# The plan counts the copy of a chunk's values; the combinations of the last batch start at other steps

### Which function is being tuned?

```python
xn = layernorm(x)
q, k, v = split(xn @ w_qkv + b_qkv)              # 16 heads of 16
p = softmax(where(j >= i, q @ k.T / 4, -inf))
s = (p @ v) @ w_out + b_out
h = relu(s0 * [xn, -xn] @ (+-k0)) * 2             # 512 -> 1024
h = relu(s1 * h @ (+-k1)) * 2                     # 1024 -> 1024
g = silu(s2 * h @ (+-k2))                         # 1024 -> 256
out = x + s * g
```

### What was edited?

The plan keeps `copied`, the time at which ScalarE's copy of a finished chunk's values is done, and lets no product start before it; it sends out pending reciprocals and gates ahead of a network's third layer. The last five combinations start at steps -14, 7, 17, 28 and 37 of the last group (before: 0, 12, 20, 28, 35), with other gaps between their events. The last one's spread no longer waits for its bias, as its gated bias goes into `v_in` and not into `inv`, and its projection stands behind all values and behind `last_sums`. The reciprocal of the last sums goes into `z`.

```diff
--- before.py
+++ after.py
@@ -558,9 +558,10 @@
 
 
 COMBINE = (("fetch", 0), ("fetch_heads", 0), ("bias", 2), ("invert", 3), ("spread", 5), ("scale", 7), ("project", 10))
-COMBINE_LATE = (("fetch", 0), ("fetch_heads", 0), ("bias", 1), ("invert", 2), ("spread", 3), ("scale", 4),
-                ("project", 6))
-COMBINE_LAST = COMBINE_LATE[:-1] + (("project", 5),)
+COMBINE_LATE = (("fetch", 0), ("fetch_heads", 0), ("bias", 2), ("invert", 2), ("spread", 4), ("scale", 6),
+                ("project", 8))
+
+COMBINE_LAST = (("fetch", 0), ("fetch_heads", 0), ("invert", 1), ("spread", 2), ("bias", 2), ("scale", 4))
 
 
 def side_events():
@@ -580,9 +581,9 @@
             out.append((n * STEPS + at, 3.5, what, n, c))
     chunks = [(n * STEPS + 11, n - NG, COMBINE) for n in range(NG, GROUPS - 1)]
     base = (GROUPS - 1) * STEPS
-    chunks += [(base, NCHUNK - CPB - 1, COMBINE), (base + 12, NCHUNK - 1, COMBINE_LATE),
-               (base + 20, NCHUNK - 2, COMBINE_LATE), (base + 28, NCHUNK - 3, COMBINE_LATE),
-               (base + 35, NCHUNK - 4, COMBINE_LAST)]
+    chunks += [(base - 14, NCHUNK - CPB - 1, COMBINE), (base + 7, NCHUNK - 1, COMBINE_LATE),
+               (base + 17, NCHUNK - 2, COMBINE_LATE), (base + 28, NCHUNK - 3, COMBINE_LATE),
+               (base + 37, NCHUNK - 4, COMBINE_LAST)]
     for e, (t, i, stages) in enumerate(chunks):
         for n, (what, gap) in enumerate(stages):
             if what in ("bias", "scale", "project"):
@@ -591,6 +592,7 @@
                 out.append((t + gap, 3.7 + 0.001 * n, what, e, i))
 
     out += [(base + 34, 3.9, "last_weights"), (TOTAL + PV_LAG, 1.0, "last_sums")]
+    out += [(TOTAL + PV_LAG, 1.5 + 0.1 * half, "project", len(chunks) - 1, chunks[-1][1], half) for half in range(2)]
     return out + [(TOTAL + PV_LAG, 2.0 + half, "last_project", half) for half in range(2)]
 
 
@@ -629,6 +631,8 @@
         self.probs_at, self.rows_at = {}, {}
         self.turns = []
 
+        self.copied = 0.0
+
     def emit(self, what, *args):
         self.out.append((what, *args))
         return len(self.out) - 1
@@ -742,7 +746,7 @@
 
     def products_from(self):
         t = self.products
-        return self.probs_at[t] if t < self.scores // 2 else float("inf")
+        return max(self.probs_at[t], self.copied) if t < self.scores // 2 else float("inf")
 
     def take_scores(self):
         t, pair = divmod(self.scores, 2)
@@ -784,7 +788,7 @@
         self.products += 1
         if stop:
             self.emit("out", g, c)
-            self.clock["ACT"] = max(self.clock["ACT"], self.clock["PE"] + self.SEEN) + 0.5
+            self.copied = self.reads("ACT", self.clock["PE"], self.EXP, CHUNK)
             self.later(self.step() + 1, 0.0, "keep", g, c)
 
     def take_network(self, count):
@@ -795,6 +799,12 @@
                 self.end_span()
                 self.emit("load_x" if q == 0 else "split_x", k + 1)
                 self.clock["POOL"] += 0.0 if q == 0 else 1.9
+            if kind == "L2":
+
+                self.end_span()
+                for event in [e for e in self.side if e[2] in ("recip", "gate")]:
+                    self.side.remove(event)
+                    self.emit(*event[2:])
             self.take(("F", self.use), "f")
         bank = self.banks["F", self.use][0]
         count = min(count, total - self.done)
@@ -965,9 +975,12 @@
 
         gated_bias = inv[:].rearrange("p k n -> p (k n)").rearrange("p (t h) -> p t h", h=H)
 
+        last_gated_bias = v_in[:].rearrange("p c t w -> p (c t w)").rearrange("p (t h) -> p t h", h=H)
+
         LAST_HEADS = (NG - 1) * GH
         LAST_ROWS = LAST_HEADS * HD - P
         sum_of, wo_last = xf[:, 0, 0:P], xf[:, 1, 0:H]
+        last_inv = z[:].rearrange("p t h -> p (t h)")
 
         bv_wide = heads_T[:, :, 0:P]
         ps = pb("ps", [P, BANKS, CHUNK])
@@ -1010,6 +1023,9 @@
         def chunk_of(c):
             return CPB - 1 - c
 
+        def gated_of(e):
+            return gated_bias if e < NCHUNK - 1 else last_gated_bias
+
         def gate_of(e, half):
 
             return gt[:] if e == NCHUNK - 1 and half == 1 else gate[:, half * FPU:(half + 1) * FPU]
@@ -1109,7 +1125,8 @@
                 elif what == "spread":
                     e, i = arg
                     sp.wait_ge(inv_stored, (e + 1) * DMA)
-                    sp.wait_ge(bias_done, 2 * (e + 1))
+                    if e < NCHUNK - 1:
+                        sp.wait_ge(bias_done, 2 * (e + 1))
                     src = scratch.inv[i].rearrange("(k h) n -> h k n", k=KH)
                     for h in range(PER):
                         n = KH if e < NCHUNK - 1 or PER + h < LAST_HEADS else 1
@@ -1225,10 +1242,10 @@
                     pool.wait_ge(bias_added, 1)
                     if e == NCHUNK - 1 and half == 1:
                         pool.wait_ge(gate_done, PIECES)
-                    pool.tensor_tensor(gated_bias[:, rows], gate_of(e, half), bo[:].unsqueeze(1).to_broadcast([P, FPU, H]),
+                    pool.tensor_tensor(gated_of(e)[:, rows], gate_of(e, half), bo[:].unsqueeze(1).to_broadcast([P, FPU, H]),
                                        ALU.mult).then_inc(gated, 1)
                     pool.wait_ge(gated, 2 * e + half + 1)
-                    pool.tensor_tensor(xs[:, rows], xs[:, rows], gated_bias[:, rows], ALU.add).then_inc(bias_done, 1)
+                    pool.tensor_tensor(xs[:, rows], xs[:, rows], gated_of(e)[:, rows], ALU.add).then_inc(bias_done, 1)
                 elif what == "scale":
                     e, i, k = arg
                     n = P if e < NCHUNK - 1 or k == 0 else LAST_ROWS
@@ -1477,27 +1494,29 @@
                     dve.wait_ge(bias_done, 2 * (e + 1))
 
                     dve.wait_ge(scaled, KH * (e + 1))
-                    dve.tensor_tensor(gated_bias[:, rows], src, gate_of(e, half), ALU.mult).then_inc(ring_read, 1)
+                    dve.tensor_tensor(gated_of(e)[:, rows], src, gate_of(e, half), ALU.mult).then_inc(ring_read, 1)
                     dve.wait_ge(ring_read, uses)
-                    dve.tensor_tensor(xs[:, rows], xs[:, rows], gated_bias[:, rows], ALU.add).then_inc(y_ready, 1)
+                    dve.tensor_tensor(xs[:, rows], xs[:, rows], gated_of(e)[:, rows], ALU.add).then_inc(y_ready, 1)
                 elif what == "last_sums":
                     src = ps[:, banks[place, 0][0]]
+
+                    dve.wait_ge(gate_done, PIECES)
                     for half in range(2):
                         cols = slice(half * PIECE, (half + 1) * PIECE)
                         dve.wait_ge(last_summed, 2)
-                        dve.reciprocal(heads_T[:, 0, cols], src[:, cols]).then_inc(last_inverted, 1)
+                        dve.reciprocal(last_inv[:, cols], src[:, cols]).then_inc(last_inverted, 1)
                         dve.wait_ge(last_inverted, half + 1)
-                        dve.tensor_tensor(sums_T[:, cols], sums_T[:, cols], heads_T[:, 0, cols], ALU.mult
+                        dve.tensor_tensor(sums_T[:, cols], sums_T[:, cols], last_inv[:, cols], ALU.mult
                                           ).then_inc(last_scaled, 1)
                 elif what == "last_project":
                     half, = arg
                     rows = slice(half * FPU, (half + 1) * FPU)
                     src = ps[:, banks[place, 0][0]].rearrange("p (t h) -> p t h", h=H)
                     dve.wait_ge(last_projected, half + 1)
-                    dve.tensor_tensor(gated_bias[:, rows], src, gate_of(NCHUNK - 1, half), ALU.mult).then_inc(last_gated, 1)
+                    dve.tensor_tensor(last_gated_bias[:, rows], src, gate_of(NCHUNK - 1, half), ALU.mult).then_inc(last_gated, 1)
                     dve.wait_ge(last_gated, half + 1)
                     dve.wait_ge(y_ready, 2 * NCHUNK)
-                    dve.tensor_tensor(xs[:, rows], xs[:, rows], gated_bias[:, rows], ALU.add).then_inc(y_ready, 1)
+                    dve.tensor_tensor(xs[:, rows], xs[:, rows], last_gated_bias[:, rows], ALU.add).then_inc(y_ready, 1)
 
 
 def build(nc, a, out):
```

### Where does the old version spend its time?

How to read it: one execution, slowest core, us unless ns; L and a number is a source line. 1 busy time by engine, 2 the same in 40 slices (tenths; PEclk the granted TensorE clock), 3 DMA queues, 4 the chain that set the end, 5 groups by cost and what they waited for, 6 DMA issues and landing times.

```text
span 2473.9 us, 50994 instructions
## 1 busy us (share of the span) xinstructions
PE 2368.8 (96%) x17616; PEld 1491.4 (60%) x17616; DVE 1801.0 (73%) x4516; ACT 1529.0 (62%) x3135; POOL 910.8 (37%) x1080
## 2 busy tenths in 40 slices
PE   7999999999999999999999999999999999999885
PEld 6786655565556666656656666655666665666542
DVE  7767777777878777777777777777777777777622
ACT  5654566666666665666666665666666666666552
POOL 1004333233334344442435343442435343443432
PEclk9999999999999999999999999999999999999986
DMA  8993111110212112121312122121312121121321
GB/s 307 355 335 87 31 39 50 30 53 25 53 32 81 46 42 80 47 76 38 90 40 75 43 53 73 44 76 38 90 43 72 43 81 51 38 75 46 96 86 53
DMA packets 157805, 192.67 MB, mean 78 GB/s; under 512 B 65276, under 2 KB 102076, under 8 KB 157560
## 3 DMA queue, kind: packets, MB, share of 16 engines
q1 hardware_dynamic: 156600, 189.41, 25.1%
q10 hardware_dynamic: 960, 0.00, 0.0%
HBM read 112.13 MB, written 76.14 MB: 76 GB/s over the span
## 4 chain that ended last, share of the span: by engine, by line
PE 88%; DMA 4%; DVE 2%; ACT 2%; issue 2%; POOL 1%; SPq 1%; POOLq 0%; ACTq 0%; DVEq 0%
PE b_ps L1325 21%; PE b_pv_ps L1303 21%; PE b_ps L1283 15%; PE b_ps L1271 15%; PE b_ps L1329 5%; PE b_ps L1322 5%; PE b_ps L1348 3%; DMA a_xs<-L_attn_x 2%; ACT b_probs L1383 2%; PE a_qk_ps L290 1%; DVE a_stats L396 1%; DVE a_qk_parts L434 1%; PE a_v_ps L300 1%; DMA b_xs<-L_attn_x 1%; PE b_ps L1291 0%
## 5 line engine op out<-in xcount | busy, mean ns | idle before, releaser
L1383 ACT ACTIVATE b_probs<-b_ps 128x512 f32<-128x512 f32 (+3 forms) x2560 | 1187.0, 538 | 673.3 <-PE b_ps L1271 658.4
L1438 DVE TENSOR_REDUCE b_part_max<-b_ps 128x1 f32<-128x512 f32 x1536 | 964.2, 682 | 286.9 <-PE b_ps L1283 280.9
L1303 PE MATMUL b_pv_ps<-b_probs,k_vst 128*32 128x512 f32 (+3 forms) x5120 | 584.9, 542 | 48.6 <-ACT b_probs L1383 32.8
L1435 DVE CUSTOM_DVE_ANT_0 b_ps<-b_ps,k_mask 128x512 f32<-128x512 f32 (+3 forms) x1024 | 476.8, 520 | 210.2 <-PE b_ps L1283 208.0
L1325 PE MATMUL b_ps<-b_u_hi,k_w 128*128 128x256 f32 x2048 | 541.8, 300 | 0.1
L1271 PE MATMUL b_ps<-k_qst,k_kst 50*128 50x512 f32 (+3 forms) x2560 | 509.0, 413 | 3.3 <-DVE b_part_max L1435 2.5
L1325 PE MATMUL b_ps<-b_u_lo,k_w 128*128 128x256 f32 x2048 | 502.4, 281 | 0.0
L1283 PE MATMUL b_ps<-k_kst,k_qst 48*128 48x512 f32 (+3 forms) x2560 | 491.4, 409 | 3.4 <-DVE b_part_max L1438 0.9
L1325 PEld LDWEIGHTS b_ps<-b_u_hi,k_w 128*128 128x128 f32 x2048 | 390.6, 191 | 84.8 <-issue 79.7
L1205 POOL CAST b_u_hi<-b_u 128x512 fp32r<-128x512 f32 x256 | 156.8, 612 | 707.0 <-ACT b_u L1411 706.7
L1283 PEld LDWEIGHTS b_ps<-k_kst,k_qst 48*128 48x128 f32 x2560 | 235.4, 186 | 278.9 <-issue 146.1
(11 more groups left out here) (101 smaller groups left out, 1852.9 us busy)
## 6 DMA issues: line engine op xcount, KB each, us to landing
qk_parts<-a_qk_parts SPq DMA_DIRECT2D x64, 512.0 KB, 4.0
k_kst<-qk_parts SPq DMA_DIRECT2D x384, 64.0 KB, 2.3
k_qst<-qk_parts SPq DMA_DIRECT2D x384, 64.0 KB, 2.3
a_xs<-L_attn_x SPq DMA_DIRECT2D x16, 512.0 KB, 5.8
xn_T<-a_xT SPq DMA_DIRECT2D x16, 512.0 KB, 5.5
v_plain<-a_v_out SPq DMA_DIRECT2D x16, 512.0 KB, 5.4
k_xf<-xn_T SPq DMA_DIRECT2D x32, 256.0 KB, 3.6
b_v_in<-v_plain SPq DMA_DIRECT2D x64, 128.0 KB, 2.6
```

Of the source, the lines that this page charges most:

```text
L1303: mm = pe.matmul(pv_ps[h * VW:(h + 1) * VW, 0:cols], vst[:, kb // TT, kb % TT, h, :], probs[:, s % P_SLOTS, h, 0:cols], start=start, stop= ...
L1383: act.activation(probs[:, s % P_SLOTS, h, 0:cols], ps[:, banks[place, half][0], 0:cols], ACT.Exp, scale=HD ** -0.5).then_inc(exp_done, 1)
L1435: dve.tensor_tensor_reduce(src, src, mask[:, 0:CHUNK - k0 % CHUNK], 1.0, -3.0e38, ALU.add, ALU.max, dst).then_inc(ring_read, 1)
L1438: dve.tensor_reduce(dst, src, AX_X, ALU.max).then_inc(ring_read, 1)
```

### How long did it take before?

| | |
|---|---|
| time, median of 3 | 2479.2 us (2477.48 to 2480.41) |
| profiled execution: its time, its span | 2475.66 us, 2473.9 us |
| TensorE matmuls | 2368.8 us busy, 96% of the span |
| VectorE | 1801.0 us, 73% |
| ScalarE | 1529.0 us, 62% |
| GpSimd | 910.8 us, 37% |
| chain that ended last | 88% TensorE, 4% DMA, 2% VectorE, 2% ScalarE |

### Did it help?

Change in run time: -1.5%.

The changed kernel takes 2438.66 us (median of 4, 2437.0 to 2443.64) against 2478.34 us of the kernel before on the same chip, a ratio of 0.9846 with a 95% interval of 0.9824 to 0.9868. In a later comparison it took 2438.67 us against 2482.12 us, a ratio of 0.9825 (0.9803 to 0.9847).

A forecast was written before the change was run, and what follows sets the result against it. TensorE was taken to bound the kernel, busy in 2368.8 of 2473.9 us, so only its waits could return: 22 us (last batch) + 17 us (body) = 39 us, giving 2440 us, range 2424 to 2460.

The forecast's parts named there:

- The body: 17 TensorE waits of values for ScalarE, 26.8 us in all: 17 us returned, mode changes and reshuffled order keeping part.
- The last batch: TensorE's waits in the last batch for scaled heads (19.3 us) and causal masks (14.3 us): 22 us gained.
- The waits that it wanted gone: Last batch: the mask waits (14.3 us) and the first projection waits (about 14 us) should go.
- what remains: 15 us: Last batch: 15 us subtracted for what the last chain (TensorE idle about 10 us) and late projections keep.
- the spread that no longer waits for its bias: Last combination's serial chain: its spread skips the wait for the bias, which cuts some 4 us.
- the inversion hidden behind the last projection: End of kernel: the last projection (9.2 us) covers VectorE's inversion of the last sums, a wait of 2.4 us.
- a balance broken in 640 steps: New order loses over 1 us at each of 64 chunk ends, last chain gives nothing back: 2500 us; slower 0.03.

### Why was the prediction right, and where its sizes were off?

The main cause of the gain is that the plan now keeps the next chunk's first product behind ScalarE's copy of the finished chunk's values. With that part alone (and the reciprocals and gates sent out ahead, which without it leave the list of events as it was) the kernel took 2450.68 us against 2481.41 us of the kernel before beside it, 30.7 us of the 40 to 43 that the whole change brought. With that part taken out of the changed kernel it took 2453.27 us (and the same instructions 2462.24 us in a second set of runs) against 2438.67. The last batch's changes are the smaller part: on top of the copy's they brought 12.0 us.

- **The body.** The prediction put 26.8 us of waits for ScalarE down to that copy and took 17 us as returned, the rest lost to changes between kinds of work and a reshuffled order. The mechanism was right: with the plan's hold taken out again, the 19 waits between 218 and 2240 us came back at 29.2 us, and each of these products starts 0.1 us after a copy's end. The loss was real, too. TensorE's idle time there fell by 24.1 us, from 32.6 to 8.5, but its busy time, counted at full clock, rose by 12.5 us over the whole kernel, with 2067 changes of work in place of 2010, 53 of the 57 more ahead of the last group. In the profiles of the three kernels without the hold it is 2331.8 to 2335.5 us, in the five with it 2347.3 to 2350.7. What the prediction left out of this part is the clock, which at times fell to half behind such a wait: one program, whose instructions stand in the same order, took 2450.85 us at a mean granted clock of 0.988 and 2470.49 us at 0.978, and in two profiles of that order the same wait of 1.7 us at 1228 us was followed by half the clock in one and by full clock in the other, a difference of 3.4 us. The time lost at half clock in the body sums to 13.7, 20.5 and 34.1 us in the three profiles without the hold and to 0 to 6.8 us in the five with it. So the body returned, in the traces, 24.1 us of idle time and 6.9 of clock less 12.5 of more work, 18.5 us, and 22.5 us by the second profile of the changed kernel (23.9 and 13.7 less 15.1): the 17 us were slightly small. How the 30.7 us divide among the three was not isolated by a run.
- **The last batch.** The prediction expected 22 us; the traces show 14.5 (11.8 us less idle time from 2240 us on and 2.7 us of clock; 13.2 and 1.3 with the second profile). The waits that it wanted gone did go: for masks from 14.3 to 0.2 us, for scaled heads ahead of the earlier projections from 14.5 to 2.8 us. The term that was mis-sized is what remains: 15 us, 10 of them ahead of the last projection. That wait alone is 15.6 us (4.7 before), and a wait of 4.4 us for a network bank, which no term held, came on top. The chain that ends the kernel is serial, one chunk's projection, store, fetch, inverses, scaling, and when the values end earlier, TensorE waits for it instead. With the old starts and gaps put back the kernel took 2441.45 us against 2438.67, a difference that the spread of runs covers: the new starts only moved idle time from masks to that wait.
- **The order of the end.** The prediction gave 4 us to the spread that no longer waits for its bias, and 2.4 us to the inversion hidden behind the last projection. This was right in its sum: with both put back the kernel took 2445.08 us, 6.4 us more. The two sizes are off in opposite ways: the trace puts 3 us to the bias and 4.4 us to the last sums with their inversion, which ran 2.0 us on TensorE between the two projections and now run while it waits anyway.
- **The sum.** 17 + 22 = 39 us met 39.7 us measured. That it came so close is in part luck, since the body's term was slightly too small and the last batch's too large by some 7 us (the first stage took 1 us more in the first pair of profiles); by the profiles alone, 32.0 and 37.1 us apart, the sum is high. The two parts do not add up either: the copy alone brought 30.7 us, the last batch's changes alone 28.1 us (2453.27 us; the same instructions took 2462.24 us in a second set of runs, a gain of 19.2 us), both together 40 to 43 us. In the traces, the last batch's changes cut idle time from 2240 us on by 17.2 us without the copy's part (46.8 to 29.6) and by 2.9 us with it (37.9 to 35.0). One piece of this is to be seen: with the copy's part in, TensorE waits 4.4 us for ScalarE ahead of 2264 us and runs at half clock behind it; the wait, 4.2 to 4.4 us, is there in all five profiles with that part and in none without. The windows of the changed kernel: bounds and length, then busy time of TensorE, its weight loads, VectorE, ScalarE and GpSimd, granted clock, DMA share, GB/s:

```profile
2255.00:2260.00 5.00, 4.48 (x43) 3.63 (x41) 1.35 (x5) 1.38 (x2) 4.78 (x6) 1.00 0.00 0
2260.00:2265.00 5.00, 1.15 (x6) 0.70 (x6) 1.37 (x6) 2.42 (x7) 3.10 (x3) 0.61 0.26 78
2265.00:2270.00 5.00, 5.00 (x22) 3.00 (x23) 2.14 (x8) 0.00 (x0) 0.63 (x1) 0.50 0.45 134
```

What ScalarE itself waits for there stands in the row of its instruction before `b_z` (start us, us, the instruction, the idle time before it):

```profile
2262.54 0.69 ACT L1420 ACTIVATE b_sig<-b_ps,k_gate_scale 128x512 f32<-128x512 f32 x1 [4.35 <-POOL b_gt L1232]
```

It is the gate of the piece before, on GpSimd. The new order has put network work off to there: chunk ends come up to 46.8 us earlier than before (the 58th of 64) and only 12.1 us earlier by the 62nd, and two third layers of the network follow each other at 2233.2 and 2262.5 us, where before they stood 70 us and more apart. That the postponed network causes the new wait is read from these times and was not tried.

The slowdown that the prediction held possible, a balance broken in 640 steps, did not come: all waits of TensorE in the body together stayed under 9 us, and what the reshuffled order costs is the 12.5 us of busy time above.

### What carries over to other kernels?

A build-time schedule should hold an instruction of an in-order engine until every read that frees its target is done, short reads too: one 0.6 us copy that the plan did not wait for cost up to 1.9 us at 19 of 64 chunk ends, and at times the clock behind it. Before moving the start of a chain, find what ends the kernel: if the chain is serial and ends it, another start only moves the wait, whereas taking an edge out of the chain and moving other work out from behind it paid, 6.4 us together here. Filling idle time is not free either: TensorE's idle time fell by 34.8 us, and 12.5 us came back as busy time (at full clock). Two fixes can be worth less together than apart, and a forecast whose sum fits can still have both terms off.

### What did the hardware show that was not expected?

A wait of 1.7 us in an otherwise full TensorE is followed by the lower clock in some executions and not in others of the same instructions. Of the waits that precede a chunk's first product, the rows below are of one program in one execution (timeline; the eight matmuls take about 1.06 us at full clock):

```profile
1228.33 1.57 PE L1320 MATMUL b_pv_ps<-b_probs,k_vst 128*32 128x512 f32 x8 [1.71 <-ACT b_probs L1400]
1928.50 1.94 PE L1320 MATMUL b_pv_ps<-b_probs,k_vst 128*32 128x512 f32 x8 [1.72 <-ACT b_probs L1400]
2067.18 1.07 PE L1320 MATMUL b_pv_ps<-b_probs,k_vst 128*32 128x512 f32 x8 [1.71 <-ACT b_probs L1400]
```

That program's time spread over 20 us in seven runs, more than most single changes here are worth, and that of the kernel before over 16 and 15 us in ten and nine runs. The kernels without these waits spread over 7 us or less in four or five runs each; but so did one kernel with them (4 us in four runs), so the count of runs has a part in it.

A small DMA in the last chain landed in 1.44 us (the store of the inverses) and 1.79 us (the last piece of their spread). The Trainium skill puts the fixed part of a DMA that GpSimd issues at about 2.0 us in "DMA: Bandwidth & Descriptors", section "Anatomy of one DMA — SWDGE (gpsimd) path". These were issued from SyncE and took less in all, so the measured figures are the ones to size such a chain with; no run here issues them from GpSimd.
